# Two more spilled y, written out behind the load of the last x, and x of the first two steps loaded in their places

## The chip, the cores and the metric

The kernel runs on one core of one Trainium2 chip. A core has TensorE (PE, matmuls), VectorE (DVE), ScalarE (ACT), GpSimd (POOL) and SyncE (SP), which here only issues DMA transfers. They run in parallel and wait for each other by semaphores. The metric is the device time of one execution in microseconds (us); the median of three runs is given.

## What is computed

```python
def _L0_cond_ref(x, weights, condition):
    W = weights[condition]
    return jnp.einsum('bct,bcd->bdt', x, W)

def _L0_ffn_ref(x, weight, bias):
    input_scale = jnp.maximum(jnp.max(jnp.abs(x)) / FP8_MAX, EPS)
    x_q = jnp.round(jnp.clip(x / input_scale, -FP8_MAX, FP8_MAX))
    weight_scale = jnp.maximum(jnp.max(jnp.abs(weight)) / FP8_MAX, EPS)
    weight_q = jnp.round(jnp.clip(weight / weight_scale, -FP8_MAX, FP8_MAX))
    out_q = jnp.einsum('bsi,oi->bso', x_q, weight_q)
    return (out_q * (input_scale * weight_scale)).astype(x.dtype) + bias

x = x + _L0_ffn_ref(_L0_cond_ref(x, L0_cond_weights, itok_B_0_15), L0_ffn_weight, L0_ffn_bias)
```

x is 128 samples of 64 x 1024 floats (32 MB). Each sample is multiplied by one of 16 matrices of 64 x 64, which gives y. The whole of y is scaled by its own largest absolute value, so no product with the 1024 x 1024 weight can start before the last y is known. That splits the kernel into two passes over x.

## The kernel before

Two samples make a pair: 128 rows of 1024 floats, 0.5 MB. There are 64 pairs. SBUF holds 50 slots of this size (`slots`, SLOTS = 49 and one more).

**First pass.** For pairs 0 to 63 SP loads x into a ring of 8 slots (`load_x`, lines 283 to 291), GpSimd picks the two matrices of the pair, TensorE multiplies (line 462; eight "flipped" pairs, 52 and 55 to 61, the other way round, line 454), ScalarE copies y out of PSUM into a slot (line 551, the last copy by halves in lines 548 and 549), and VectorE takes the maximum (line 610). y of three pairs (53, 54, 63) stays in PSUM. All other y must stay in slots until the second pass; as they are too many, 12 of them (`spilled`) are written out to DRAM (`spill`, lines 293 to 296) and their slots used again. The lists `order`, `kept` and `flipped` say which y is where. Pair 63's x comes last, in two halves (line 287), once GpSimd has picked all matrices (line 334), and goes to the last slot. When its y is done, that slot takes the bias (line 337).

**The passage.** Between the last y and the first product VectorE finishes the maxima, TensorE spreads the maximum to all rows, VectorE works out the scales, and ScalarE and VectorE round and clip the first y.

**Second pass.** It has 64 steps; step n works on pair `order[n]`. ScalarE rounds y to int16 (line 557), VectorE clips it into f16 (`clip`, line 653), TensorE makes 16 matmuls of 128 x 512 (line 487; the last step ends with 16 of 256 columns, line 525), VectorE adds the bias to x, which SP has loaded again (`add_bias`, line 663, load in line 322), then the scaled product to that (`finish`, line 670), and SP stores the result (line 327). PSUM has four products' room: product n + 4 waits for `finish(n)`. ScalarE may round step n only after the product of three steps before (flipped steps not counted), and product n waits for its clip. The flipped pairs are rounded in a slot and turned by a DMA transpose that ScalarE issues.

**The order of SP's work.** `second_pass_slots` (lines 138 to 163) plans it. Every slot that comes free is in the list `free`, with a due time in steps and what frees it: `y` (this y has been rounded), `turned` (a flipped product is done) or `result` (the store out of it has landed). Each x and each y brought back (`back`, line 332) takes the earliest free slot. The list `transfers`, sorted by these times, is what SP works off in order (lines 338 to 344), with a wait for the slot ahead of each load (`wait_for_slot`). The earliest free slots are those of y that have been rounded, so no x of the second pass can be loaded before the scale is known. SP is strictly in order: what is queued behind a wait waits too.

**The order of VectorE's work.** The clips of steps 0 to 3 come first, then the wait for the bias. Then, for step n below LATE: clip of step n + 4, sum (`add_bias`) of n, result (`finish`) of n. From LATE on: clip of n + 3, result of n, sum of n + 1.

Of the kernel before, what the change touches and what calls it, by code (L numbers as in the profile page):

```python
# [18 lines left out]
SLOTS = 49  # L19
TRANSIT = 5  # L20
# [3 lines left out]
def adaln_ffn_kernel(nc: bass.Bass, x, x_half, cond, cond_w, ffn_wt, ffn_b, out):  # L24
# [6 lines left out]
    D = C  # L31
    NCOND = cond_w.shape[1] // D
    _, O = ffn_wt.shape
    PAIRS = B * C // P
    TC = T // P
# [11 lines left out]
    LAST = PAIRS - RING  # L47
    PLACED = LAST - 3
    IN_PSUM = (PLACED, PLACED + 1, PAIRS - 1)
    spilled = [13, 17, 21, 22, 26, 29, 30, 33, 35, 38, 39, 42]  # L50
    flipped = [PLACED - 1] + list(range(LAST - 1, PAIRS - 2))
    copied = [p for p in range(PAIRS) if p not in IN_PSUM]
    kept = [p for p in copied if p not in spilled and p not in flipped]
    N_SPILL = len(spilled)
    assert len(kept) + len(flipped) == SLOTS and not set(spilled) & set(flipped)

    def copies(p):

        return sum(k <= p for k in copied)
# [41 lines left out]
    def x_slot(p):  # L101

        return SLOTS if p == PAIRS - 1 else p % RING

    def y_slot(p):

        return slot_of[p] if p < PLACED else x_slot(p)
# [22 lines left out]
    def rounds(n):  # L130

        return sum(k not in flip_steps for k in range(n + 1))
# [5 lines left out]
    def second_pass_slots():  # L138

        free, transfers, x_of, back_of, ready = [], [], {}, {}, []
        for n, p in enumerate(order):
            if n in flip_steps:
                free.append((n + 1.0, "turned", n, y_slot(p)))
            elif p in kept and n != FLIP_PLACE:
                free.append((max(n - 1.6, 0.7), "y", n, y_slot(p)))
            transfers.append((n + 2.6 + (n < 7), "store", n))
            ready.append((max(n - 7.0, 0.0), "x", n))
        ready += [(19.0 + 2.6 * j, "back", j) for j in range(N_SPILL)]  # L150
        for due, kind, n in sorted(ready):
            taken = min(free)
            free.remove(taken)
            at = max(due, taken[0])
            transfers.append((at, kind, n))
            if kind == "x":
                x_of[n] = taken[1:]
                free.append((max(at, n + 2.6 + (n < 7)) + 3.0, "result", n, taken[3]))
            else:
                back_of[n] = taken[1:]  # L160
                step = order.index(spilled[n])
                free.append((step - 1.6, "y", step, taken[3]))
        return x_of, back_of, [t[1:] for t in sorted(transfers)]

    x_of, back_of, transfers = second_pass_slots()

    def x_slot2(n):

        return x_of[n][2]
# [10 lines left out]
    with ExitStack() as ctx:  # L180
# [3 lines left out]
        def sem(name):  # L184
            return ctx.enter_context(nc.semaphore(name))
# [38 lines left out]
        def w_raw(c):  # L224
            return slots[:, W_AT + c, :]
# [20 lines left out]
        s_spill = [sem(f"y_spilled{r}") for r in range(TRANSIT)]  # L246
# [27 lines left out]
        s_yred = sem("y_reduced")  # L274
# [6 lines left out]
        @block.sync  # L281
        def _(sp):
            def load_x(p):
                if p in s_xhalf:
                    for h in range(2):
                        half_t = slice(h * BANK, (h + 1) * BANK)
                        sp.dma_start(slots[:, x_slot(p), half_t], x_rows[p * P:(p + 1) * P, half_t]
                                     ).then_inc(s_xhalf[p][h], 16)
                    return
                rows = x_half[flipped.index(p)] if p in flipped else x_rows[p * P:(p + 1) * P, :]  # L290
                sp.dma_start(slots[:, x_slot(p), :], rows).then_inc(s_xload[x_slot(p)], 16)

            def spill(p):
                sp.wait_ge(s_ycopy, 2 + copies(p))
                j = spilled.index(p)
                sp.dma_start(y_dram[j * P:(j + 1) * P, :], slots[:, y_slot(p), :]).then_inc(s_spill[j % TRANSIT], 16)

            sp.dma_start(slots[:, SLOTS, :], cond_w).then_inc(s_wcond, 16)  # L298
            for p in range(RING):
                load_x(p)  # L300
            for p in range(LAST - 1):
                sp.wait_ge(s_y, RING + p + 1)
                load_x(p + RING)
                if p - 1 in spilled:
                    spill(p - 1)
                if p in W_AT_PAIR:
                    c = W_AT_PAIR.index(p)
                    sp.dma_start(w_raw(c), ffn_wt[c * P:(c + 1) * P, :]).then_inc(s_wload[c], 16)

            def wait_for_slot(had):  # L310

                kind, m, _ = had
                if kind == "y":
                    sp.wait_ge(s_round, rounds(m))
                elif kind == "turned":
                    sp.wait_ge(s_main, 2 + m + 1)
                else:
                    sp.wait_ge(s_stored[m % STORES], 16 * (m // STORES + 1))

            def load_again(n):  # L320
                wait_for_slot(x_of[n])
                sp.dma_start(slots[:, x_slot2(n), :], x_rows[order[n] * P:(order[n] + 1) * P, :]
                             ).then_inc(s_xback[n % BACKS], 16)

            def store(n):
                sp.wait_ge(s_fin, FEW + n + 1)
                sp.dma_start(out_rows[order[n] * P:(order[n] + 1) * P, :], slots[:, x_slot2(n), :]
                             ).then_inc(s_stored[n % STORES], 16)

            def y_back(j):  # L330
                wait_for_slot(back_of[j])
                sp.dma_start(slots[:, back_of[j][2], :], y_dram[j * P:(j + 1) * P, :]).then_inc(s_yback[j % 4], 16)

            sp.wait_ge(s_sel, PAIRS)
            load_x(PAIRS - 1)
            sp.wait_ge(s_y, RING + PAIRS)
            sp.dma_start(bias, ffn_b.rearrange("(a o) -> a o", a=1).broadcast_to([P, O])).then_inc(s_bias, 16)
            for kind, n in transfers:
                if kind == "x":
                    load_again(n)  # L340
                elif kind == "back":
                    y_back(n)
                elif n < PAIRS - 1:
                    store(n)
            for k, part in enumerate(LAST_PARTS):
                sp.wait_ge(s_fin, FEW + PAIRS + k)
                sp.dma_start(out_rows[order[PAIRS - 1] * P:(order[PAIRS - 1] + 1) * P, part],
                             slots[:, x_slot2(PAIRS - 1), part]).then_inc(s_stored[STORES - 1], 16)
            for r in range(STORES):
                sp.wait_ge(s_stored[r], 16 * (PAIRS // STORES + (r == STORES - 1) * (len(LAST_PARTS) - 1)))  # L350

        @block.gpsimd
        def _(pool):
# [14 lines left out]
            def indices(pairs):  # L368
                _, idx = nc.values_load_multi_w_load_instructions(
                    cond_in[0:1, bass.ds(pairs * 4, 4)], engines=[mybir.EngineType.Pool], min_val=0, max_val=NCOND - 1,  # L370
                    skip_runtime_bounds_check_because="cond_in is clamped to the table's range")
                return idx
# [213 lines left out]
        def _(dve):  # L586
# [48 lines left out]
            p = IN_PSUM[-1]  # L635
# [13 lines left out]
            def clip(n):  # L649

                if n not in flip_steps:
                    dve.wait_ge(s_round, rounds(n))
                    dve.tensor_scalar(x_q_of(n).bitcast(F16), x_q_of(n), -Q_MAX, Q_MAX, ALU.max, ALU.min  # L653
                                      ).then_inc(s_xq, 1)
                if n + FLIP_ROUND in flip_steps:
                    k = flip_steps.index(n + FLIP_ROUND)
                    dve.wait_ge(s_flround, k + 1)
                    dve.tensor_scalar(staged(k), flip_place, -Q_MAX, Q_MAX, ALU.max, ALU.min).then_inc(s_flclip, 1)  # L658

            def add_bias(n):  # L660
                dve.wait_ge(s_xback[n % BACKS], 16 * (n // BACKS + 1))
                xn = slots[:, x_slot2(n), :]
                dve.tensor_tensor(xn, xn, bias, ALU.add).then_inc(s_biased, 1)  # L663
# [17 lines left out]
                clip(n)  # L681
            dve.wait_ge(s_bias, 16)

            LATE = 6
            for n in range(PAIRS - 1):
                if n < LATE:
                    clip(n + 4)
                    add_bias(n)
                    finish(n)
                    continue  # L690
                if n == LATE:
                    add_bias(n)
# [32 lines left out]
```

## Time and profile before

| | |
|---|---|
| median of 3 runs | 346.58 us (346.27 to 347.06) |
| profiled execution | 346.06 us |
| its span, first to last instruction | 344.1 us |
| TensorE busy | 336.9 us (98%) |
| VectorE busy | 267.9 us (78%) |
| ScalarE busy | 136.1 us (40%) |
| moved by DMA | 120.93 MB, mean 351 GB/s |

The engines' shares are averages over two passes with different limits. The first pass runs to about 108 us, the passage from there to 120 us, the second pass from 120 us to the end. Where a row says "x_q", "w_sel" or "slots" as the output of a rounding or a clip, it is one of the places in which a rounded y may lie. Idle time of an engine that others don't wait for costs nothing.

### The profile page before, as it was taken

Reading aid. Unit: us, or ns where it says so; the run is one execution under the profiler, and the core shown is the slowest. Engines: PE = TensorE matmul, PEld = TensorE weight load, DVE = VectorE, ACT = ScalarE, POOL = GpSimd, SP = SyncE. Lnnn points to the kernel's source line nnn. Section 1 sums busy time; section 2 is a strip of 40 time slices with the busy share of each in tenths; the row PEclk is TensorE's granted clock in tenths of the full one; section 3 lists DMA queues with packets and bytes.
Section 4 is the critical chain, followed back from the end, with each engine's and each line's share of the span. In section 5 each row is a group of like instructions: output and inputs, shape, how many; then the busy total and the mean of one; then the engine's idle time right before and its main releaser. Section 6 shows DMA issues by size and latency. Waiting matters only on the chain.

```text
span 344.1 us, 5384 instructions
## 1 busy us (share of the span) xinstructions
PE 336.9 (98%) x2025; PEld 208.2 (60%) x2025; DVE 267.9 (78%) x288; ACT 136.1 (40%) x129; POOL 40.5 (12%) x144
## 2 busy tenths in 40 slices
PE   7999999999998999999999999999999999999996
PEld 6999999999983544444444444444444444444443
DVE  0666999867789828889978868597787869698686
ACT  1555555555555452324343414242432232232210
POOL 3222222265652000000000000000000000000000
PEclk9999999999999999999999999999999999999999
DMA  7999999999999217999999999999999999999744
GB/s 257 418 409 408 414 409 417 416 417 420 415 416 378 68 61 220 329 326 417 418 408 416 340 412 408 416 412 411 397 366 422 260 404 335 336 315 279 301 201 183
DMA packets 41594, 120.93 MB, mean 351 GB/s; under 512 B 12129, under 2 KB 12386, under 8 KB 41570
## 3 DMA queue, kind: packets, MB, share of 16 engines
q1 hardware_dynamic: 33120, 118.50, 89.6%
q10 hardware_dynamic: 8450, 2.10, 3.6%
q8 instruction: 16, 0.26, 0.3%
q14 instruction: 8, 0.07, 0.0%
HBM read 78.64 MB, written 39.85 MB: 344 GB/s over the span
## 4 chain that ended last, share of the span: by engine, by line
PE 90%; DMA 5%; DVE 3%; ACT 1%; issue 0%; SPq 0%; DVEq 0%
PE ps L487 64%; PE ps L462 25%; DMA slots<-in_x 5%; DVE y_max L610 3%; PE ps L454 1%; PE ps L525 1%; ACT slots L551 0%; PE ps L439 0%; PE ps L433 0%; ACT slots L548 0%; DVE slots L670 0%; SPq L298 0%; ACT x_q L564 0%; DVE all_max L598 0%; DVE x_q L678 0%
## 5 line engine op out<-in xcount | busy, mean ns | idle before, releaser
L487 PE MATMUL ps<-w_qt,x_q 128*128 128x512 f16 x600 | 133.3, 379 | 0.3 <-DVE x_q L678 0.3
L462 PE MATMUL ps<-w_sel,slots 128*128 128x128 f32 x896 | 101.4, 275 | 1.5 <-DMA slots<-in_x 1.5
L462 PEld LDWEIGHTS ps<-w_sel,slots 128*128 128x128 f32 x896 | 100.5, 192 | 3.6 <-issue 3.5
L487 PEld LDWEIGHTS ps<-w_qt,x_q 128*128 128x128 f16 x600 | 58.6, 98 | 71.3 <-PE ps L439 0.7
L610 DVE TENSOR_REDUCE y_max<-slots 128x1 f32<-128x1024 f32 x60 | 72.4, 1219 | 25.8 <-ACT slots L551 25.5
L670 DVE SCALAR_TENSOR_TENSOR slots<-ps,scal,slots 128x1024 f32<-128x1024 f32 (+1 forms) x66 | 82.4, 1249 | 12.8 <-PE ps L487 9.9
L551 ACT ACTIVATE slots<-ps 128x1024 f32<-128x1024 f32 x60 | 61.1, 1023 | 50.2 <-PE ps L462 45.5
L663 DVE TENSOR_TENSOR slots<-slots 128x1024 f32<-128x1024 f32 x64 | 77.8, 1217 | 2.4 <-DMA slots<-in_x 2.4
L557 ACT ACTIVATE x_q<-slots,scal 128x1024 int16<-128x1024 f32 x35 | 40.2, 1149 | 91.7 <-PE ps L487 91.7
L487 PE MATMUL ps<-w_qt,w_sel 128*128 128x512 f16 x288 | 65.1, 379 | 0.0
L487 PEld LDWEIGHTS ps<-w_qt,w_sel 128*128 128x128 f16 x288 | 28.2, 98 | 34.0
L557 ACT ACTIVATE w_sel<-slots,scal 128x1024 int16<-128x1024 f32 x18 | 20.7, 1150 | 44.1 <-PE ps L487 44.1
L378 POOL COPY w_sel<-slots 64x64 f32 x112 | 26.6, 237 | 61.7 <-PE ps L462 52.1
L653 DVE TENSOR_SCALAR x_q<-x_q 128x1024 f16<-128x1024 int16 x37 | 15.6, 423 | 20.0 <-ACT x_q L557 20.0
L487 PE MATMUL ps<-w_qt,slots 128*128 128x512 f16 x128 | 28.9, 379 | 0.0
L487 PEld LDWEIGHTS ps<-w_qt,slots 128*128 128x128 f16 x128 | 12.5, 98 | 15.1
L653 DVE TENSOR_SCALAR w_sel<-w_sel 128x1024 f16<-128x1024 int16 x18 | 7.6, 423 | 6.7 <-ACT w_sel L557 6.7
L623 DVE TENSOR_REDUCE w_max<-slots 128x1 f32<-128x1024 f32 x8 | 9.7, 1210 | 0.0
L400 POOL TENSOR_SCALAR w_qt<-slots,scal 128x1024 int16<-128x1024 f32 x8 | 9.2, 1150 | 1.1 <-POOL w_sel L378 0.4
L578 ACT ACTIVATE slots<-slots,scal 128x1024 int16<-128x1024 f32 x8 | 9.1, 1132 | 0.0
L454 PE MATMUL ps<-slots,x_q 64*64 64x512 f32 x64 | 8.1, 609 | 0.9 <-issue 0.9
L658 DVE TENSOR_SCALAR slots<-slots 128x1024 f16<-128x1024 int16 x8 | 3.4, 424 | 2.5 <-ACT slots L578 2.5
(35 smaller groups left out, 39.8 us busy)
## 6 DMA issues: line engine op xcount, KB each, us to landing
slots<-in_x SPq DMA_DIRECT2D x118, 512.0 KB, 10.6
out<-slots SPq DMA_DIRECT2D x63, 512.0 KB, 10.1
y_dram<-slots SPq DMA_DIRECT2D x12, 512.0 KB, 11.4
slots<-y_dram SPq DMA_DIRECT2D x12, 512.0 KB, 12.0
slots<-in_ffn_wt SPq DMA_DIRECT2D x8, 512.0 KB, 9.5
slots<-in_x_half SPq DMA_DIRECT2D x8, 512.0 KB, 8.3
slots<-in_x SPq DMA_DIRECT2D x4, 256.0 KB, 4.5
slots<-in_cond_w SPq DMA_DIRECT2D x1, 512.0 KB, 3.4
```

Source lines behind the costliest of these rows:

```text
L378: last = pool.tensor_copy(place, w_all[rows, bass.ds(idx[2 * (p % 2) + h], 1), :] .rearrange("p a d -> p (a d)"))
L400: pool.tensor_scalar(w_int(c), w_raw(c), scal[:, 0:1], 0.0, ALU.mult, ALU.add).then_inc(s_wint, 1)
L454: last = pe.matmul(y_at(p)[cols, g * BANK:(g + 1) * BANK], w_pair[rows, flipped.index(p) % FLIP_W, cols], slots[rows, x_slot(p), h * BANK: ...
L462: last = pe.matmul(y_at(p)[:, c * P:(c + 1) * P], slots[:, x_slot(p), c * P:(c + 1) * P], w_sel[:, p % SELS, :], start=True, stop=True)
L487: return pe.matmul(product_at(n)[:, half_out], weights[:, c * P:(c + 1) * P].bitcast(F16), w_qt[:, c, half_out], start=(c == 0), stop=(c = ...
L551: act.activation(slots[:, slot, :], y_at(p), ACT.Copy).then_inc(s_ycopy, 1)
L557: act.activation(x_q_of(n), y, ACT.Copy, scale=scal[:, 1:2]).then_inc(s_round, 1)
L610: dve.tensor_reduce(y_max[:, p:p + 1], y, axis=AX_X, op=ALU.max, apply_absolute_value=True).then_inc(s_yred, 1)
L623: link(dve.tensor_reduce(w_max[:, c:c + 1], w_raw(c), axis=AX_X, op=ALU.max, apply_absolute_value=True))
L653: dve.tensor_scalar(x_q_of(n).bitcast(F16), x_q_of(n), -Q_MAX, Q_MAX, ALU.max, ALU.min).then_inc(s_xq, 1)
L663: dve.tensor_tensor(xn, xn, bias, ALU.add).then_inc(s_biased, 1)
L670: dve.scalar_tensor_tensor(xn, product, scal[:, 2:3], xn, ALU.mult, ALU.add).then_inc(s_fin, 1)
```

## The change

Pairs 50 and 51 join the spilled ones. Their y are written out not in the loop of the first pass but behind the load of the last x (their copies are long done then), and the first two entries of `transfers`, x of steps 0 and 1, follow at once, each behind the landing of the spill whose slot it takes (21 and 47), and ahead of the bias. 14 y now come back instead of 12. Pairs 50 and 51 move from steps 46 and 47 to steps 61 and 63 of `order`; the flipped steps stay where they are. In the plan the stores of the first seven steps stand one step earlier, and the backs two steps earlier. LATE goes from 6 to 3.

```diff
     IN_PSUM = (PLACED, PLACED + 1, PAIRS - 1)
-    spilled = [13, 17, 21, 22, 26, 29, 30, 33, 35, 38, 39, 42]
+    LATE_SPILLS = (50, 51)
+    spilled = [13, 17, 21, 22, 26, 29, 30, 33, 35, 38, 39, 42, *LATE_SPILLS]
...
-        free, transfers, x_of, back_of, ready = [], [], {}, {}, []
+        free, transfers, x_of, back_of, ready = [(-1.0, "spilled", p, y_slot(p)) for p in LATE_SPILLS], [], {}, {}, []
...
-            transfers.append((n + 2.6 + (n < 7), "store", n))
-            ready.append((max(n - 7.0, 0.0), "x", n))
-        ready += [(19.0 + 2.6 * j, "back", j) for j in range(N_SPILL)]
+            transfers.append((n + 2.6, "store", n))
+            ready.append((max(n - 7.0, -1.0), "x", n))
+        ready += [(17.0 + 2.6 * j, "back", j) for j in range(N_SPILL)]
...
-                free.append((max(at, n + 2.6 + (n < 7)) + 3.0, "result", n, taken[3]))
+                free.append((max(at, n + 2.6) + 3.0, "result", n, taken[3]))
...
-                if p - 1 in spilled:
+                if p - 1 in spilled and p - 1 not in LATE_SPILLS:
                     spill(p - 1)
...
+                elif kind == "spilled":
+                    j = spilled.index(m)
+                    sp.wait_ge(s_yred, 2 + m + 1)
+                    sp.wait_ge(s_spill[j % TRANSIT], 16 * (j // TRANSIT + 1))
...
             load_x(PAIRS - 1)
+            for p in LATE_SPILLS:
+                spill(p)
+            for kind, n in transfers[:len(LATE_SPILLS)]:
+                load_again(n)
             sp.wait_ge(s_y, RING + PAIRS)
             sp.dma_start(bias, ffn_b.rearrange("(a o) -> a o", a=1).broadcast_to([P, O])).then_inc(s_bias, 16)
-            for kind, n in transfers:
+            for kind, n in transfers[len(LATE_SPILLS):]:
...
-            LATE = 6
+            LATE = 3
```

The queue of SP from the load of the last x on, before. `w_sel_ready` is the wait for GpSimd's last pick, `y_done` for the last y, `y_rounded` for a freed slot, `out_ready` for a result:

```order
L287 DMA slots<-in_x 128x512 [waits w_sel_ready]
L287 DMA slots<-in_x 128x512
L337 DMA slots<-in_ffn_b 128x1024 [waits y_done]
L322 DMA slots<-in_x 128x1024 [waits y_rounded] x3
L327 DMA out<-slots 128x1024 [waits out_ready]
L322 DMA slots<-in_x 128x1024 [waits y_rounded]
L327 DMA out<-slots 128x1024 [waits out_ready]
```

And now, where `y_spilled2` and `y_spilled3` are the landings of the two spills:

```order
L288 DMA slots<-in_x 128x512 [waits w_sel_ready]
L288 DMA slots<-in_x 128x512
L297 DMA y_dram<-slots 128x1024 [waits y_copied] x2
L327 DMA slots<-in_x 128x1024 [waits y_spilled2,y_reduced]
L327 DMA slots<-in_x 128x1024 [waits y_spilled3,y_reduced]
L346 DMA slots<-in_ffn_b 128x1024 [waits y_done]
L327 DMA slots<-in_x 128x1024 [waits y_rounded] x2
L332 DMA out<-slots 128x1024 [waits out_ready]
```

Two spills and two loads stand ahead of the bias, and two loads instead of three ahead of the first store.

VectorE's queue from the clip of step 6 on, before (TENSOR_SCALAR is a clip, TENSOR_TENSOR a sum, whose wait names the x of its step, SCALAR_TENSOR_TENSOR a result):

```order
L653 TENSOR_SCALAR x_q<-x_q 128x1024 [waits y_rounded]
L663 TENSOR_TENSOR slots<-slots 128x1024 [waits x_loaded_again2]
L670 SCALAR_TENSOR_TENSOR slots<-ps,scal,slots 128x1024 [waits x_plus_bias_ready,product_done]
L653 TENSOR_SCALAR x_q<-x_q 128x1024 [waits y_rounded]
L663 TENSOR_TENSOR slots<-slots 128x1024 [waits x_loaded_again3]
L670 SCALAR_TENSOR_TENSOR slots<-ps,scal,slots 128x1024 [waits x_plus_bias_ready,product_done]
L653 TENSOR_SCALAR w_sel<-w_sel 128x1024 [waits y_rounded]
L663 TENSOR_TENSOR slots<-slots 128x1024 [waits x_loaded_again4]
```

And now:

```order
L662 TENSOR_SCALAR x_q<-x_q 128x1024 [waits y_rounded]
L672 TENSOR_TENSOR slots<-slots 128x1024 [waits x_loaded_again2]
L679 SCALAR_TENSOR_TENSOR slots<-ps,scal,slots 128x1024 [waits x_plus_bias_ready,product_done]
L672 TENSOR_TENSOR slots<-slots 128x1024 [waits x_loaded_again3]
L679 SCALAR_TENSOR_TENSOR slots<-ps,scal,slots 128x1024 [waits x_plus_bias_ready,product_done]
L672 TENSOR_TENSOR slots<-slots 128x1024 [waits x_loaded_again4]
L662 TENSOR_SCALAR x_q<-x_q 128x1024 [waits y_rounded]
L679 SCALAR_TENSOR_TENSOR slots<-ps,scal,slots 128x1024 [waits x_plus_bias_ready,product_done]
```

The clip of step 7 moved from ahead of the sum of step 3 to behind the sum of step 4.

## Rows read from the trace of the kernel before

**Rows 1.** The chain that ended last, in time: start us, us, what

```profile
107.22 9.17 DVE y_max L610 x8
116.39 0.02 issue
116.42 0.60 ACT slots L548
...
120.00 219.45 PE ps L487 x1016
339.45 1.76 PE ps L525 x16
```

**Rows 2.** Busy time of each engine in stretches; columns in the first line

```profile
core 0: us, PE busy (x) PEld busy (x) DVE busy (x) ACT busy (x) POOL busy (x), PEclk, DMA share, GB/s
108.00:113.00 5.00, 4.47 (x37) 1.10 (x34) 5.00 (x6) 4.01 (x6) 0.31 (x2) 1.00 0.69 270
113.00:117.00 4.00, 3.68 (x32) 3.49 (x32) 4.00 (x5) 1.58 (x3) 0.00 (x0) 1.00 0.00 0
120.00:150.00 30.00, 30.00 (x140) 13.62 (x140) 19.49 (x24) 11.80 (x11) 0.00 (x0) 1.00 0.63 209
150.00:210.00 60.00, 60.00 (x279) 27.19 (x278) 52.87 (x60) 21.51 (x20) 0.00 (x0) 1.00 1.03 400
```

**Rows 3.** Waits, 120 to 344 us: us in total, times, longest us

```profile
DVE slots L663 <- DMA slots<-in_x: 2.4, 5, 0.8
...
PE ps L487 <- DVE x_q L678: 0.3, 1, 0.3
```

**Rows 4.** Passage: timeline of PE, then line L610 (ns min/median/max, starts) twice

```profile
112.85 3.84 PE L462 MATMUL ps<-w_sel,slots 128*128 128x128 f32 x32
...
L610 DVE TENSOR_REDUCE y_max<-slots x3: 1208/1220/1220, 107.2 to 109.5; 128x1 f32<-128x1024 f32 x3
...
L610 DVE TENSOR_REDUCE y_max<-slots x2: 1210/1215/1220, 112.9 to 114.0; 128x1 f32<-128x1024 f32 x2
```

**Rows 5.** Timeline of SP's DMA queue: start us, us of issuing, what

```profile
108.38 0.80 SPq L287 DMA_DIRECT2D slots<-in_x  x2
116.72 0.33 SPq L337 DMA_DIRECT2D slots<-in_ffn_b  x1
122.67 9.39 SPq L322 DMA_DIRECT2D slots<-in_x  x3
132.11 0.43 SPq L327 DMA_DIRECT2D out<-slots  x1
```

**Rows 6.** Landings: 108:110 us, whole page, line L322 in 120:150 and 300:344

```profile
slots<-in_x SPq DMA_DIRECT2D x2, 256.0 KB, 4.0
...
y_dram<-slots SPq DMA_DIRECT2D x12, 512.0 KB, 11.4
...
DMA to landing us min/median/max: 3.1/4.4/6.5
...
DMA to landing us min/median/max: 14.1/14.1/14.3
```

**Rows 7.** Timeline of VectorE (DVE), last column: idle before it, and its releaser

```profile
128.36 0.43 DVE L653 TENSOR_SCALAR x_q<-x_q 128x1024 f16<-128x1024 int16 x1 [3.13 <-ACT x_q L557]
128.70 1.22 DVE L663 TENSOR_TENSOR slots<-slots 128x1024 f32<-128x1024 f32 x1
130.03 1.28 DVE L670 SCALAR_TENSOR_TENSOR slots<-ps,scal,slots 128x1024 f32<-128x1024 f32 x1
131.74 0.43 DVE L653 TENSOR_SCALAR w_sel<-w_sel 128x1024 f16<-128x1024 int16 x1 [0.42 <-ACT w_sel L557]
...
135.19 0.43 DVE L653 TENSOR_SCALAR x_q<-x_q 128x1024 f16<-128x1024 int16 x1 [0.51 <-ACT x_q L557]
...
138.65 0.43 DVE L653 TENSOR_SCALAR x_q<-x_q 128x1024 f16<-128x1024 int16 x1 [0.26 <-ACT x_q L557]
...
148.29 1.28 DVE L670 SCALAR_TENSOR_TENSOR slots<-ps,scal,slots 128x1024 f32<-128x1024 f32 x1
```

**Rows 8.** Timelines near the end: SP's queue, then VectorE

```profile
309.26 0.47 SPq L322 DMA_DIRECT2D slots<-in_x  x1
...
335.51 2.35 DVE L663 TENSOR_TENSOR slots<-slots 128x1024 f32<-128x1024 f32 x2
```

More of the change, by code:

```diff
@@ L54, in adaln_ffn_kernel @@
     N_SPILL = len(spilled)
-    assert len(kept) + len(flipped) == SLOTS and not set(spilled) & set(flipped)
+    assert len(kept) + len(flipped) + len(LATE_SPILLS) == SLOTS and not set(spilled) & set(flipped)
     def copies(p):
```

## The prediction

> **What bounds the kernel now.** I read the chain of work that ended last in order of time, then the busy time of the engines in stretches, then the waits of the second pass, and only then the timelines around the place of the change. The chain has two pieces that matter [rows 1]. From 120.00 us on it is one unbroken piece of 1016 TensorE matmuls, 219.45 us, and behind them 16 shorter ones of 1.76 us. 219.45 / 1016 is 216.0 ns a matmul, so a step of 16 takes 3.456 us, and step n begins at 120.00 + 3.456 n. The stretches show the same pace whether the transfers are idle or crowded: 140 matmuls in 30 us at 209 GB/s, 279 in 60 us at 400 GB/s, 4.67 and 4.65 a us, with the granted clock at 1.00 [rows 2]. And in the whole second pass TensorE has one wait, of 0.3 us, before its first matmul [rows 3]. So the second pass is TensorE's own work, with no stall that an earlier x could take out. What can still move the end is the moment at which the second pass starts.
>
> Ahead of it is the passage. There the chain is VectorE: eight maxima over y without a gap, 9.17 us from 107.22 on, then a copy, the scale and the first rounding [rows 1]. The transfers are quiet: 270 GB/s over 108 to 113 us, nothing at all over 113 to 117 us [rows 2]. The queue of SP issues the two halves of the last x at 108.38 us, then the bias at 116.72 us, then the first x of the second pass only at 122.67 us [rows 5]. That hole is where the change puts its transfers.
>
> **The two spills in the passage.** They are two issues of SP, 0.43 us each as its store at 132.11 us [rows 5], at about 109.2 and 109.6 us, 0.5 MB each. At the 400 GB/s of the crowded stretch [rows 2] both together move in 1.05 / 0.4 = 2.6 us. What they wait for, the copies of y 50 and 51, was done long before. What could they delay? First, the x of pair 63, issued just ahead of them. It landed 4.0 us after issue [rows 6], the second half at about 108.8 + 4.0 = 112.8 us. TensorE reads it in the second half of the piece that starts at 112.85 us, from 112.85 + 1.92 = 114.8 us [rows 4]: 2.0 us of cover. The bounds: zero if the x stays ahead of the spills, and below zero nothing is to be had, since TensorE doesn't wait for this x. If the transfers share evenly, the x lands up to 2.6 us later, at 115.4 us, and TensorE loses 0.6 us. I take zero, because the cover is nearly as long as the whole new traffic. Second, the engines themselves: the maximum over y took 1208 to 1220 ns while the transfers were busy and 1210 to 1220 ns while they were idle [rows 4], so VectorE's chain of eight does not feel traffic. Cost: 0 us, bounds 0 and 0.6.
>
> On the first of these points the Trainium skill, "DMA: Bandwidth & Descriptors", section "Queues, rings and completion order", says that each DMA engine takes the descriptors of one ring in ring order, and that one issuing sequencer has one ring on each. By that rule the spills stand behind the last x and delay it by nothing; by even sharing, as worked out above, the price is 0.6 us.
>
> **x of steps 0 and 1, and the bias behind them.** SP now stops twice ahead of the bias, for the landing of each spill. The landing of a spill in an idle stretch isn't in the trace. The bounds are 4.0 us (the halves of the last x, in this same passage) and 11.4 us (the median of the 12 spills of the crowded first pass) [rows 6]. I take about 5 us, as the passage is quiet. The two x are then issued between 113.2 and 121.1 us, and land 3.1 to 6.5 us later, by the x of 120 to 150 us [rows 6]: at the worst 127.6 us. VectorE adds the bias to x of step 0 at 128.70 us [rows 7]. The only thing queued behind SP's waits is the bias and what follows it. The bias goes at 116.72 us as before if the spills land by then, at the worst at 121.5 us, and lands at the worst 6.5 us later, at 128.0 us. VectorE's wait for it stands just ahead of the clip at 128.36 us, before which VectorE was idle for 3.13 us [rows 7]. So even the worst is hidden, under 3.13 us of idle VectorE. Cost: 0 us. Gain: 0 us too, since in the kernel before x of step 0 wasn't waited for either: the add at 128.70 us starts as soon as the clip lets it, and that clip waits for ScalarE's rounding of step 4, which by the code waits for TensorE's product 1 [rows 7].
>
> The Trainium skill, "DMA: Bandwidth & Descriptors", section "Anatomy of one DMA", speaks against this step: it says that the semaphore comes only once the target has confirmed the last byte, and that this takes longest where the target is HBM, as it is for a spill. Its fit gives 2.0 us + 0.524 MB / 436 GB/s = 3.2 us a transfer, an estimate from that page, or 6.4 us for spill and x together; no row of before shows a spill in an idle stretch.
>
> **The steps after that.** All x move two places ahead in the freed slots. The waits of VectorE for x, 2.4 us in five places of steps 2 to 7, should go [rows 3]. They are not on the path: the step with the least room was step 5, whose result was ready at 148.29 + 1.28 = 149.6 us, and the product that needs its bank, step 9, started at 120.00 + 9 x 3.456 = 151.1 us. 1.5 us of cover becomes more, and TensorE gets nothing of it.
>
> **LATE from 6 to 3.** Clips and sums change places on VectorE. Before, the clip of step 7 came at 138.65 us [rows 7], 5.1 us before product 7 starts at 144.2 us. Now it stands behind the result of step 3 and the sum of step 4. From the clip of step 6 at 135.19 us, with the pitches 0.34 (128.36 to 128.70) and 1.33 (128.70 to 130.03) for a clip and a sum [rows 7], and at most 1.33 for a result: sum 2, result 2, sum 3, result 3, sum 4 take 135.19 + 0.34 + 5 x 1.33 = 142.2 us, and clip 7 ends 0.43 us later, at 142.6 us. That leaves 1.6 us of cover. Cost: 0 us. From step 4 on the order is that of before.
>
> **Two more y to bring back.** 2 x 0.5 MB of loads come in, but x of steps 0 and 1 have left the second pass, so its traffic is unchanged. The queue is nowhere near its last moment late either: the last x was issued at 309.26 us, landed at most 14.3 us later, at 323.6 us, and was added from 335.51 + 1.13 = 336.6 us [rows 6, 8]. It stands behind the same store (53) in the new list. The last y back now stands behind store 48, not 44: about 120.00 + 49 x 3.456 + 1.3 = 290.6 us, landed by about 305 us, and it is rounded after product 60, at 120.00 + 61 x 3.456 = 330.8 us. Cost: 0 us.
>
> **Sum.** 346.06 us of the profiled execution (span 344.1 us and 2.0 us around it) + 0 = 346.06 us. The median of the runs, 346.58 us, lies 0.5 us above it, so the forecast for the median is 346.6 us.
>
> **The rivals.**
> 1. Slower by a late clip 7. If x of step 4 lands as in the crowded stretches, VectorE stands before sum 4 with clip 7 queued behind it. x of step 4 can be issued at about 131.7 us, when ScalarE has rounded step 5 (VectorE's clip of it started at 131.74 us [rows 7]). With 14.1 us to landing [rows 6] it is there at 145.8 us; the sum, then clip 7 end at 145.8 + 1.33 + 0.43 = 147.6 us, against a product due at 144.2 us: 3.4 us, 350.0 us. The point from which it decides is a landing 10.7 us after issue (131.7 + 10.7 + 1.33 + 0.43 = 144.2). The x of this stretch took 3.1 to 6.5 us [rows 6], and two of them now leave it. Chance 0.05.
> 2. Slower by a late x of pair 63. If its landing grew to the 11.4 us of the crowded first pass [rows 6], TensorE would start on it at 120.2 us in place of 114.8 us: 5.4 us, 352.0 us. It decides from 2.0 us of delay on. Against it: two transfers of 2.6 us are no crowd. Chance 0.06, most of it at a fraction of that price.
> 3. Faster by the waits of VectorE. If the 2.4 us of waits for x were paid for at the end after all, the time would be 346.6 - 2.4 = 344.2 us. Against it: TensorE has no wait in 219.45 us [rows 1, 3]. Chance 0.05, which also stands for a gain in the passage that I don't see.
> 4. The transfers don't fit into the passage. If the spills take 11.4 us to land, x of steps 0 and 1 come at the start of the second pass, as before, and the change does not do what it says. By the bounds above the time stays 346.6 us. Chance 0.08.
>
> **How the numbers follow.** The forecast with everything hidden has 0.76, and with rival 4 that makes 0.84 for a time that doesn't move by more than 0.2% (0.7 us), about what a measurement of this kernel can tell from no change. Rivals 1 and 2 give 0.11 for slower, rival 3 0.05 for faster. The range is 0.8 us on both sides of the median, as far as the runs of before lie apart (346.27 to 347.06 us), and on the upper side the 0.6 us of a last x that is a little late: 345.8 to 348.0 us.
>
> **What would show it.** Right: the chain again has one piece of some 1016 matmuls at 216.0 ns that starts near 120.0 us, behind eight maxima in 9.2 us; the stretch of 113 to 117 us no longer shows 0 GB/s; SP issues two x before the bias; VectorE's waits for x are gone or below 1 us; clip 7 ends by about 142.6 us. Wrong: a wait of TensorE for the last x (rival 2) or for the clip at step 7 (rival 1); a start of the long piece more than 0.7 us away from 120.0 us; matmuls at another pace than 216 ns; or VectorE's maxima longer than 1220 ns in the passage.

## The result, and the profile after

| | before | after |
|---|---|---|
| median of 22 runs | 346.57 us (345.89 to 347.96) | 346.12 us (345.08 to 346.62) |
| profiled execution | 346.06 us | 346.28 us |
| its span | 344.1 us | 344.4 us |

The ratio is 0.9984, with a 95% interval of 0.9976 to 0.9991. The changed kernel is faster by about half a microsecond. That is less than the 0.2% the forecast called no change, but it lies outside the measurement's own interval. The forecast said that nothing is gained, and that was wrong. The median of 346.12 us does lie in its range of 345.8 to 348.0 us, but that range is as wide as the scatter of the runs, so this says nothing for the mechanism. The pair of profiled executions can't show it: there the changed kernel is the slower one, by 0.3 us. So the first question was whether the gain is real, and the second where it sits if a pair of traces doesn't have it.

The chain that ended last of the changed kernel (start us, us, what), beside [rows 1]:

```profile
107.53 9.17 DVE y_max L619 x8
116.70 0.02 issue
116.72 0.61 ACT slots L557
...
120.31 219.45 PE ps L496 x1016
339.75 1.76 PE ps L534 x16
```

All pieces have the length they had. Only the start is 0.31 us later, and it was so before the place of the change (107.53 against 107.22 us). That much the first pass, in which the change moves nothing up to that point, varies from one execution to the next: in the twelve further traces below, the long piece starts between 119.54 and 120.32 us. It has no part in the gain: the mean start is 119.96 us in the nine traces without the early x and 119.96 us in the five with them.

The stretches, to compare with [rows 2] (columns as there), and SP's queue, to compare with [rows 5]:

```profile
108.00:113.00 5.00, 4.47 (x40) 0.95 (x32) 5.00 (x5) 4.30 (x5) 0.47 (x2) 1.00 0.97 371
113.00:117.00 4.00, 3.99 (x36) 3.65 (x32) 4.00 (x5) 1.30 (x2) 0.00 (x0) 1.00 0.70 247
```

```profile
108.68 0.80 SPq L288 DMA_DIRECT2D slots<-in_x  x2
109.53 0.91 SPq L297 DMA_DIRECT2D y_dram<-slots  x2
114.64 1.53 SPq L327 DMA_DIRECT2D slots<-in_x  x2
117.02 0.33 SPq L346 DMA_DIRECT2D slots<-in_ffn_b  x1
122.98 5.94 SPq L327 DMA_DIRECT2D slots<-in_x  x2
```

The hole is filled as the change says: 247 GB/s where there was nothing, and two x issued ahead of the bias. The landings of 109 to 118 us, to compare with [rows 6] (KB each, median us to landing):

```profile
y_dram<-slots SPq DMA_DIRECT2D x2, 512.0 KB, 5.4
slots<-in_x SPq DMA_DIRECT2D x2, 512.0 KB, 3.9
slots<-in_x SPq DMA_DIRECT2D x2, 256.0 KB, 4.1
slots<-in_ffn_b SPq DMA_DIRECT2D x1, 512.0 KB, 5.4
```

The last x (the 256 KB halves) landed in 4.1 us instead of 4.0: the spills behind it took nothing from it. TensorE's piece of pairs 62 and 63 is 3.84 us long, as in [rows 4]. VectorE in steps 2 to 5, to compare with [rows 7]:

```profile
135.50 0.43 DVE L662 TENSOR_SCALAR x_q<-x_q 128x1024 f16<-128x1024 int16 x1 [0.50 <-ACT x_q L566]
135.84 1.22 DVE L672 TENSOR_TENSOR slots<-slots 128x1024 f32<-128x1024 f32 x1
137.16 1.28 DVE L679 SCALAR_TENSOR_TENSOR slots<-ps,scal,slots 128x1024 f32<-128x1024 f32 x1
...
142.02 0.42 DVE L662 TENSOR_SCALAR x_q<-x_q 128x1024 f16<-128x1024 int16 x1
...
145.02 1.28 DVE L679 SCALAR_TENSOR_TENSOR slots<-ps,scal,slots 128x1024 f32<-128x1024 f32 x1
```

No sum waits for an x any more (2.4 us in [rows 3]). Clip 7 ends at 142.44 us, and product 7 is due at 120.31 + 24.19 = 144.50 us: 2.06 us of cover, where 1.6 us was forecast.

### The profile page after: what moved, and what is told of

Same layout as the page of the kernel before. It is cut to its first block, busy times and chain, and to the rows that moved or that the text cites. A ratio compares the mean times of both kernels' runs of the same rounds, so it can differ in the third digit from the quotient of the medians.

```text
span 344.4 us, 5392 instructions
## 1 busy us (share of the span) xinstructions
PE 338.0 (98%) x2025; PEld 209.1 (61%) x2025; DVE 267.5 (78%) x288; ACT 136.1 (40%) x129; POOL 40.5 (12%) x144
## 4 chain that ended last, share of the span: by engine, by line
PE 90%; DMA 5%; DVE 3%; ACT 1%; issue 0%; SPq 0%; DVEq 0%
PE ps L496 64%; PE ps L471 25%; DMA slots<-in_x 5%; DVE y_max L619 3%; PE ps L463 1%; PE ps L534 1%; ACT slots L560 0%; PE ps L448 0%; PE ps L442 0%; ACT slots L557 0%; DVE slots L679 0%; SPq L299 0%; ACT x_q L573 0%; DVE all_max L607 0%; DVE x_q L687 0%
```

## The experiments

Each kernel was timed against the kernel before on the same chip. "Due" below is always the start of the long piece plus 3.456 us for each step ahead. The cover of a clip is the time from its end to the moment at which its product is due. Where TensorE does wait for a clip, its product starts 0.14 us after the clip's end (154.82 and 154.96 us in the next trace), so the last 0.14 us of a cover can't be used.

**Is it real?** The kernel before, unchanged, timed against itself, and the changed kernel once more.

> The kernel before, unchanged, timed against itself. It shows how far a ratio of this kind of measurement strays with no change at all, and gives a second trace of the kernel before. If the measured 0.9984 of the change is a real gain, this ratio lies within about 0.0008 of 1 and its interval holds 1. If the theory is that run to run drift made it, this one strays by 0.0015 as well. In the trace, the second pass is again one piece of 1016 matmuls in 219.45 us; if the theory of small stalls in some executions holds, a second trace may show a piece that is broken at steps 5 to 9.

Measured: 1.0004 (0.9992 to 1.0016). The second trace of the very same kernel shows what the first did not. Its chain:

```profile
120.07 24.35 PE ps L487 x112
144.44 1.16 ACT x_q L557
...
145.62 5.09 DMA slots<-in_x
...
150.74 1.24 DVE slots L663
152.00 0.02 DVEq L667
...
152.07 1.28 DVE slots L670
153.35 1.13 DVE slots L663
154.48 0.34 DVE x_q L653
...
154.96 184.91 PE ps L487 x856
```

The long piece is broken. Product 10 starts at 154.96 us, due at 120.07 + 34.56 = 154.63 us: 0.33 us late. Read backwards, it waited for its clip (L653), the clip stood behind the sum of step 7 (L663), that behind the result of step 6 (L670), and that behind the sum of step 6, which waited for its x. A third trace:

> The kernel before, unchanged, for a third trace and the price of doing nothing. Theory A: ratio 1.000; its clip of step 10 ends between 0.5 us before and 0.5 us after the moment at which product 10 is due (34.56 us after the start of the long piece), as in the traces so far: 0.45 us before, 0.33 us and 0.17 us of a stall.

Measured: 1.0000 (0.9990 to 1.0011). With no change at all the ratio strays by 0.0004 at most in these two; the 0.0016 of the change is more than that, and the further timings of the early x below bear it out. The product that stalls is 10; the first expectation had looked for it at steps 5 to 9. Timeline of the third trace's VectorE and then its TensorE (last column: idle before it, and its releaser):

```profile
147.74 1.22 DVE L663 TENSOR_TENSOR slots<-slots 128x1024 f32<-128x1024 f32 x1 [1.94 <-DMA slots<-in_x]
149.07 1.28 DVE L670 SCALAR_TENSOR_TENSOR slots<-ps,scal,slots 128x1024 f32<-128x1024 f32 x1
150.94 1.23 DVE L663 TENSOR_TENSOR slots<-slots 128x1024 f32<-128x1024 f32 x1 [0.59 <-DMA slots<-in_x]
152.27 1.28 DVE L670 SCALAR_TENSOR_TENSOR slots<-ps,scal,slots 128x1024 f32<-128x1024 f32 x1
153.47 1.22 DVE L663 TENSOR_TENSOR slots<-slots 128x1024 f32<-128x1024 f32 x1
154.61 0.42 DVE L653 TENSOR_SCALAR x_q<-x_q 128x1024 f16<-128x1024 int16 x1
```

```profile
150.89 3.62 PE L487 MATMUL ps<-w_qt,x_q 128*128 128x512 f16 x16
155.17 3.61 PE L487 MATMUL ps<-w_qt,x_q 128*128 128x512 f16 x16 [0.67 <-DVE x_q L653]
```

Product 10 was due at 119.82 + 34.56 = 154.38 us and is 0.79 us late. x of step 5 kept VectorE waiting for 1.94 us, that of step 6 for 0.59 us. In the first trace x of step 5 cost 0.81 us and x of step 6 nothing (the 0.32 us below is x of step 7), and the same clip was ready just in time. These are the rows of the kernel before that no group ahead of the prediction holds:

```profile
146.97 1.22 DVE L663 TENSOR_TENSOR slots<-slots 128x1024 f32<-128x1024 f32 x1 [0.81 <-DMA slots<-in_x]
...
152.55 1.23 DVE L663 TENSOR_TENSOR slots<-slots 128x1024 f32<-128x1024 f32 x1 [0.32 <-DMA slots<-in_x]
153.69 0.42 DVE L653 TENSOR_SCALAR x_q<-x_q 128x1024 f16<-128x1024 int16 x1
```

Clip 10 ended at 154.11 us, product 10 was due at 154.56 us: 0.45 us of cover, 0.31 us of it usable, not the 1.5 us that the prediction took for the least. The size of the stalls follows from it. Counted from the start of the long piece, clip 10 ended at 34.11, 34.75 and 35.21 us in the three traces; with the 0.14 us behind it, that is 0.31 us early, 0.33 us late and 0.79 us late against the 34.56 us at which product 10 is due.

**Do the buffers in DRAM do it?** The changed kernel also has a longer `y_dram`.

```diff
-        y_dram = nc.dram_tensor("y_dram", [N_SPILL * P, T], F32)
+        y_dram = nc.dram_tensor("y_dram", [(N_SPILL + 2) * P, T], F32)
```

> The kernel before with the DRAM buffer of the spilled y 14 pairs long instead of 12, of which 12 are used; no instruction moves. Theory D (the measured gain comes from where the buffers lie in DRAM, as the first pass's transfers are close to their limit): ratio 0.998. All others: 1.000.

Measured: 0.9999 (0.9985 to 1.0013). No. As its instructions are those of before, its trace is a fourth of the old order. Its chain:

```profile
120.00 34.69 PE ps L487 x160
...
154.73 184.91 PE ps L487 x856
```

Product 10 started at 154.73 us, due at 120.00 + 34.56 = 154.56 us, 0.17 us late. The four traces of the old order thus lose 0, 0.33, 0.79 and 0.17 us at product 10, 0.32 us in the mean.

**The two halves of the change.** First all of it but VectorE's order:

```diff
-            LATE = 3
+            LATE = 6
```

> The change with LATE left at 6: two late spills, early x, the moved stores and backs. Theory A (the gain comes from the transfers, by more room of VectorE in steps 2 to 9): ratio 0.998, and VectorE's waits for x are 0. Theory B (the gain comes from VectorE's order): ratio 1.000. Theory C (drift): anything within 0.0015 of 1.

Measured: 0.9985 (0.9974 to 0.9996), and VectorE has no wait for an x. The second pass is unbroken:

```profile
119.74 219.45 PE ps L496 x1016
```

The transfers alone give the whole gain; LATE 3 adds nothing that can be measured. Then VectorE's order alone, in the kernel before:

```diff
-            LATE = 6
+            LATE = 3
```

> The kernel before with LATE 3 in place of 6, nothing else: rival 1 of the prediction, the clip of step 7 behind a late x. From the rows of before, the sum of step 4 waits for its x until 143.2 us and takes 1.13 us, the clip then ends at 144.8 us, while product 7 is due at 144.2 us. Expected if the price is as worked out: one wait of TensorE of 0.6 to 0.8 us at product 7, ratio 1.002. If VectorE's order alone made the gain: ratio 0.998. If neither matters: 1.000.

Measured: 1.0042 (1.0027 to 1.0057), 1.5 us slower. Its VectorE, and its TensorE:

```profile
147.84 1.23 DVE L663 TENSOR_TENSOR slots<-slots 128x1024 f32<-128x1024 f32 x1 [2.51 <-DMA slots<-in_x]
148.98 0.42 DVE L653 TENSOR_SCALAR w_sel<-w_sel 128x1024 f16<-128x1024 int16 x1
```

```profile
140.62 7.28 PE L487 MATMUL ps<-w_qt,x_q 128*128 128x512 f16 x32
149.55 3.61 PE L487 MATMUL ps<-w_qt,w_sel 128*128 128x512 f16 x16 [1.65 <-DVE w_sel L653]
```

The mechanism is that of rival 1, a clip behind a sum that waits for its x. The place expected was product 7. It lost only 0.2 us there (7.28 us for two products in place of 7.07), and the rest at product 8, whose clip stands behind the sum of step 5. Product 8 came at 149.55 us, due at 119.91 + 27.65 = 147.56 us: 2.0 us in all, against the 0.6 to 0.8 us expected. So x of step 5 is the late one. That agrees with the third trace, where it cost 1.94 us of waiting.

**One part of the plan alone.** The stores of the first seven steps one step earlier, in the kernel before:

```diff
-            transfers.append((n + 2.6 + (n < 7), "store", n))
+            transfers.append((n + 2.6, "store", n))
...
-                free.append((max(at, n + 2.6 + (n < 7)) + 3.0, "result", n, taken[3]))
+                free.append((max(at, n + 2.6) + 3.0, "result", n, taken[3]))
```

> The kernel before with one part of the changed plan alone: the stores of the first seven steps one step earlier, no late spills, LATE 6. x of steps 2 and 3 now stand behind the stores of steps 0 and 1 and x of step 6 behind that of step 4. Theory A (room comes from x being early, not from early stores): no gain, ratio 1.000 to 1.003, since x of step 7 and with it the clip of step 10 come no earlier. If the earlier stores made the gain: 0.9985.

Measured: 1.0062 (1.0037 to 1.0087), 2.1 us slower, more than expected. In its trace the long piece resumes at 155.60 us, due at 119.81 + 34.56 = 154.37 us: 1.2 us late, after four waits for an x of 4.2 us in all. The early stores cost time alone; only the x that are two places ahead make them harmless. The trace explains 1.2 of the 2.1 us, and it is of one of the fastest executions (347.13 us). The runs scattered from 347.09 to 350.61 us. The two slowest, 349.67 and 350.61 us, show a granted clock of 0.995; the median, 348.26 us, shows 1.00, and what it waited for was not seen.

**Is it the clip of step 10?** The change moves bytes and buffers too. If only that clip matters, moving it alone must give the same. In the kernel before:

```diff
-            LATE = 6
+            LATE = 8
```

> The kernel before with LATE 8 in place of 6, no spill and no transfer moved: clips 10 and 11 now stand ahead of the sums of steps 6 and 7 instead of behind the sum of step 7. Theory A (the change gained by taking away a stall of product 10, whose clip stands behind the sum of step 7, which waits for its x): that clip ends near 149.9 us, some 4 us before product 10, and the least cover is about 2 us; ratio 0.9985, the whole gain without any early x. Theory E (the gain comes from the traffic of transfers being spread otherwise): ratio 1.000.

Measured: 0.9991 (0.9982 to 1.0000). And once more, since the interval held both answers:

> LATE 8 in the kernel before, once more. The first time it gave 0.9991, less than the 0.9985 of the early x, with an interval that holds both. If the stall of product 10 is the whole gain: 0.9985. If some executions still stall at product 9, which needs the result of step 5 (its cover was 0.7 us in the trace of this form, where x of step 5 came late): 0.999.

Measured: 0.9980 (0.9971 to 0.9989). The two together stand at 0.9986, as the early x do. Both traces have the second pass in one piece of 219.45 us, so the stall at product 9, which the second expectation named as a possibility, is in neither. The waits for the late x are all still there, but clip 10 no longer stands behind them. In the second of the two traces:

```profile
147.66 1.23 DVE L663 TENSOR_TENSOR slots<-slots 128x1024 f32<-128x1024 f32 x1 [1.88 <-DMA slots<-in_x]
148.99 1.28 DVE L670 SCALAR_TENSOR_TENSOR slots<-ps,scal,slots 128x1024 f32<-128x1024 f32 x1
150.19 0.42 DVE L653 TENSOR_SCALAR x_q<-x_q 128x1024 f16<-128x1024 int16 x1
151.25 1.23 DVE L663 TENSOR_TENSOR slots<-slots 128x1024 f32<-128x1024 f32 x1 [0.65 <-DMA slots<-in_x]
```

```profile
119.80 219.45 PE ps L487 x1016
```

Nearly the same waits (1.88 and 0.65 us) as in the third trace of before (1.94 and 0.59 us), which lost 0.79 us; here the second pass is unbroken, as clip 10 ends at 150.61 us, 3.8 us before its product is due.

**How much room is there?** One maximum over the bias, of 1.2 us, its result not used, ahead of clip 10, in the kernel before and in the changed one:

```diff
                 elif n + 3 < PAIRS:
+                    if n == 7:
+                        dve.tensor_reduce(part_max[:, 0:1], bias, axis=AX_X, op=ALU.max)
                     clip(n + 3)
```

> The kernel before with one maximum of 1.2 us (pitch 1.13 us, over the bias, result not used) put on VectorE just ahead of the clip of step 10. The covers of that clip were 0.45 us in the first trace and none in the second, where product 10 waited. Theory A: product 10 starts 0.7 to 1.1 us late, ratio 1.002 to 1.003, and the trace shows a wait of PE for DVE x_q L653 near 155 us. If VectorE had the 1.5 us of cover that the prediction read at step 5: ratio 1.000.

Measured: 1.0040 (1.0026 to 1.0054), 1.4 us slower, with an interval of 0.9 to 1.9 us that holds the 1.13 us put in. 1.002 to 1.003 was expected. The trace:

```profile
153.92 1.21 DVE L695 TENSOR_REDUCE part_max<-slots 128x1 f32<-128x1024 f32 x1
155.05 0.42 DVE L653 TENSOR_SCALAR x_q<-x_q 128x1024 f16<-128x1024 int16 x1
```

```profile
155.61 3.61 PE L487 MATMUL ps<-w_qt,x_q 128*128 128x512 f16 x16 [0.73 <-DVE x_q L653]
```

Product 10 was due at 120.19 + 34.56 = 154.75 us and came 0.86 us late.

> The changed kernel with the same maximum at the same place. Its clip of step 10 ended at 150.4 us, 4.4 us before product 10, and the next clips gain room too. Theory A: nothing is lost, ratio 0.9985 to the kernel before, as without the maximum. Otherwise, if VectorE's order gives no room: 1.001 to 1.002.

Measured: 0.9983 (0.9974 to 0.9992), the same as without the maximum. The same work at the same place costs most or all of its time before the change (0.86 us in the trace, 1.4 us in the runs) and none after it. That places the lack of room in the kernel before at this clip.

Last, three maxima ahead of clip 7 of the changed kernel, the clip that has the least room there:

```diff
                 elif n + 3 < PAIRS:
+                    if n == 4:
+                        for spare in (part_max[:, 0:1], w_max[:, 0:1], w_max[:, 1:2]):
+                            dve.tensor_reduce(spare, bias, axis=AX_X, op=ALU.max)
                     clip(n + 3)
```

> The changed kernel with three maxima (3 x 1.13 us, results not used) ahead of the clip of step 7, which has the least room there by its trace: it ended at 142.44 us, 2.06 us before product 7 was due at 144.50 us. Theory A: product 7 starts 3.39 - 2.06 = 1.3 us late, the trace shows a wait of PE for DVE x_q L662 there, and the ratio to the kernel before is 0.9986 + 1.3 / 346 = 1.0024. With no room at all it would be 3.4 us, 1.0084; with more room elsewhere hidden 0.9986.

Measured: 1.0029 (1.0019 to 1.0039); expected 1.0024. In its trace:

```profile
144.97 0.42 DVE L662 TENSOR_SCALAR x_q<-x_q 128x1024 f16<-128x1024 int16 x1
```

```profile
145.53 3.61 PE L496 MATMUL ps<-w_qt,x_q 128*128 128x512 f16 x16 [1.32 <-DVE x_q L662]
```

Product 7 came 1.46 us after it was due (119.88 + 24.19 = 144.07 us). 3.39 us put in, 1.46 us lost: 1.9 us of room. The trace after shows 2.06 us of cover, of which the last 0.14 us can't be used: the same 1.9 us.

**The changed kernel again:**

> The changed kernel once more, for a second trace and a second ratio. Theory A: ratio 0.9985 again, and the second pass is one unbroken piece of 1016 matmuls in 219.45 us, since the least room is 2.0 us (clip of step 7). Drift: a ratio near 1.000.

Measured: 0.9993 (0.9984 to 1.0002), an interval that just holds 1, with an unbroken piece of 219.45 us from 120.32 us on. The changed transfers were timed four times in forms that should not differ (0.9984, 0.9993, 0.9985 without LATE 3, 0.9983 with a maximum more): 0.9986 in the mean, 0.5 us.

## Why the prediction was wrong, point by point

**"The second pass is TensorE's own work, with no stall that an earlier x could take out": this is the step that failed.** It held for the one execution that was read. Three more traces with the same order of instructions lose 0.33, 0.79 and 0.17 us at product 10. With 0.45 us of cover in the first, the wait comes and goes with the landing of the x of these steps, above all x of step 5. So the term of the sum that stood at 0 for the second pass was a gain: 0.5 us by the runs, 0.32 us by the traces.

**"The step with the least room was step 5, 1.5 us": mis-sized.** For the kernel before, the search for the least cover went over the results (`finish`) only. Clips have due times too, and clip 10 is the first that comes only three steps ahead of its product, behind a sum that waits for its x: 0.45 us. The same working that the prediction made for clip 7 of the changed kernel, made for clip 10 of the kernel before, would have found it.

**Rival 3** named the right rows (VectorE's waits for x) and dismissed them, since TensorE had no wait in the trace. Its price, all 2.4 us of them, was too high: only what exceeds the cover of clip 10 reaches TensorE. Its other half, a gain in the passage, did not come about: the long piece starts at 119.96 us in the mean with and without the early x. The gain is the 0.5 us of the runs, and the stall itself 0.32 us in the mean of four traces.

**The passage: right.** The last x landed in 4.1 us, and the eight maxima took 9.17 us again. The Trainium skill, "DMA: Bandwidth & Descriptors", section "Queues, rings and completion order", has a ring's descriptors taken in ring order, by which the spills delay the x ahead of them by nothing; the 0.1 us of difference agrees. Even sharing, 2.6 us later, and rival 2 are out.

**The spills' landings: right.** About 5 us was taken, 5.0 and 5.8 us were measured. x of steps 0 and 1 landed by about 115.8 + 4.3 = 120.1 us, 8.9 us before the first sum at 129.01 us. They followed the spills as the change says, so rival 4 is out. The fit of the Trainium skill, "DMA: Bandwidth & Descriptors", section "Anatomy of one DMA — SWDGE (gpsimd) path", gave an estimate of 3.2 us a transfer. The page fits it to transfers that GpSimd issues, and these are SP's, which the prediction didn't say. The x took 3.4 to 4.3 us, near it, and the spills 1.8 to 2.6 us more than it; the measurement decides. The same section says that the confirmation takes longest where the target is HBM, and that spills took longer than loads has this direction.

**The bias: right.** Issued 117.02 us, landed 5.4 us later at 122.4 us, needed at 128.66 us.

**Clip 7 by LATE 3: right**, 2.06 us of cover for 1.6 forecast, and 1.9 us when measured by filling it. Rival 1 did not come about in the changed kernel; without the early x it does, at product 8, for 1.5 us in the runs. One sentence of this step was wrong: "From step 4 on the order is that of before". LATE 3 also puts clip 8 behind the sum of step 5 and clip 9 behind the sum of step 6; before, each stood ahead of the sum one step earlier. The order is the old one only from the result of step 6 on. That is why the loss without the early x fell on product 8, of which the prediction says nothing. In the changed kernel clip 8 ends at 145.10 us, 2.9 us before its product is due, so it cost nothing there.

**Backs: no loss, as forecast.** The trace after puts one idle time of ScalarE of 2.3 us down to a y brought back. The two idle times behind it, put down to TensorE, are 2.31 us each: it is the usual wait for the product, and no product waited for the clips behind it.

**What stays open.** The traces lose 0.32 us in the mean, while the timed gains of the changed forms are 0.2 to 0.6 us and of LATE 8 0.3 to 0.7 us. Within their intervals these agree, but four traces don't show that the stall of product 10 is all of it. It may be larger in executions that were not traced: the slowest run of each timing of the old order took 347.2 to 348.0 us, that of each timing with the early x or with LATE 8 346.4 to 346.8 us (without the maxima ahead of clip 7). Why x of step 5 sometimes takes 4.4 us to land and sometimes 5.3 us was not tried.

## What to carry to other kernels

Where an engine runs at 100% and no wait shows in the trace, list the cover of every instruction that it depends on, of each kind, not of one kind, and hold the least against the scatter of the landings behind it: a cover of 0.45 us behind a transfer whose landing varied by 0.9 us was a stall in three of four traces here. A second trace of the unchanged kernel, or an instruction of known length, its result not used, put in ahead of the suspected one, can show what the first trace hides. And before transfers are made earlier, see whether the instruction that must not wait can stand ahead of the one that does: LATE 8, one number, gives the same 0.14% as two more spills, 2.1 MB of traffic and a new plan.

## What the runs showed of the hardware

Two writes of 0.5 MB to DRAM, queued right behind the last x, landed in 5.0 and 5.8 us, the two loads just behind them in 3.4 and 4.3 us, and the bias behind those in 5.4 us, where it took 3.9 us in the kernel before with the queue empty. The landing of one and the same load (x of step 5), issued 22.5 and 22.6 us after the start of the long piece, took 4.4 us in one execution and 5.3 us in another. Where TensorE waited for a clip, its product started 0.14 us after the clip's end; the start of the second pass moved by up to 0.8 us from trace to trace (119.54 to 120.32 us), always before the place of any edit. With 1.00 or 0.999 of the granted clock in every trace, TensorE's pace had no part in the differences between them: 216.0 ns a matmul in all.
